# The first query block's projection and rotation moved from the head of the attention phase into the last chunk of the expert phase

## What was changed

A set of tiles and semaphores (`Opening`) is created ahead of both phases and lives through both. `w_qkv`, the cosine and sine tables and two column blocks of the normalised input are loaded in chunk 1 of the expert phase. In the last chunk, after the `up` products of groups 3 to 6, TensorE projects one quarter each of block 0's queries and keys into `p_m`; VectorE reads them at units 5, 7, 9 and 11; SyncE issues the swap, and GpSimd adds. The keys' tile takes the place of `x_all`'s blocks, four blocks further back, and four tiles of the gates share memory with `raw_sin`. The attention phase begins with the scores of block 0. Its remaining constants are issued by two engines: five by SyncE and seven by ScalarE, and the projections of block 1 are read by VectorE between the steps of the position tables..

```diff
+Opening = namedtuple("Opening", "joint wqkv cos sin xT raw raw_sin rot wqkv_loaded angles xT_loaded rot_loaded "
+                     "filled read ropeq ropek")
...
+    return Opening(
+        joint=sb("joint", [P, BLOCKS + QB, D]), wqkv=sb("wqkv", [D, 3 * H * HD]), cos=sb("cos", [P, L]), sin=sb("sin", [P, L]),
+        xT=sb("a_xT", [P, QB, P]), raw=sb("raw", [P, PAIRS, P]), raw_sin=sb("raw_sin", [P, 2, 2, PAIRS // 2, P]),
+        rot=sb("rot", [P, 2, 2, PAIRS // 2, P]), wqkv_loaded=sem("wqkv_loaded"), angles=sem("angles"),
+        xT_loaded=[sem(f"xT_loaded{i}") for i in range(QB)], rot_loaded=[sem(f"rot_loaded{i}") for i in range(2)],
+        filled=sem("o_filled"), read=sem("o_read"), ropeq=sem("ropeq"), ropek=sem("ropek"))
...
-        x_all = sb("x_all", [P, BLOCKS, D])
+        x_all = o.joint[:, QB:, :]
+        kk = o.joint[:, 0:BLOCKS, :].rearrange("p (k b) n -> p k (b n)", b=QB)
+        late = o.raw_sin[:].rearrange("p a b c n -> p (a b c n)")
+        ex, prob, t1, first = (late[:, k * G * E:(k + 1) * G * E].rearrange("p (g e) -> p g e", e=E) for k in range(4))
...
+            def load_opening():
+                sp.dma_start(o.wqkv[:], w_qkv).then_inc(o.wqkv_loaded, 16)
+                sp.dma_start(o.cos[:], c["c_cos"]).then_inc(o.angles, 16)
+                sp.dma_start(o.sin[:], c["c_sin"]).then_inc(o.angles, 16)
+                sp.wait_ge(xT_stored, 16 * 3)
+                for i in range(2):
+                    sp.dma_start(o.xT[:, i, :], xnT_dram[0, :, i * P:(i + 1) * P]).then_inc(o.xT_loaded[i], 16)
+
+            def rotate(half):
+                sp.wait_ge(o.read, 2 * half + 2)
+                for h in range(4):
+                    to, fr = h * 32, (h ^ 1) * 32
+                    sp.dma_start(o.rot[to:to + 32, half], o.raw_sin[fr:fr + 32, half]).then_inc(o.rot_loaded[half], 16)
...
+                    if n == 1 and g == 4:
+                        load_opening()
...
+            for half in range(2):
+                rotate(half)
...
+            for half in range(2):
+                four = slice(4 * half, 4 * half + 4)
+                pool.wait_ge(o.rot_loaded[half], 64)
+                nc.gpsimd.tensor_tensor(o.raw[:, four], o.raw[:, four], o.rot[:, half, 0], ALU.add).then_inc(o.ropeq, 1)
+                nc.gpsimd.tensor_tensor(kk[:, four, 0:P], kk[:, four, 0:P], o.rot[:, half, 1], ALU.add).then_inc(o.ropek, 1)
...
+            def queries_or_keys(j, unit):
+                if unit == 0:
+                    dve.wait_ge(o.angles, 32)
+                    dve.wait_ge(x_biased, CHUNKS)
+                dve.wait_ge(o.filled, unit + 1)
+                r = slice((j % 2) * 4, (j % 2) * 4 + 4)
+                to = kk[:, r, 0:P] if j // 2 else o.raw[:, r, :]
+                table = lambda t: t[:, 0:P].unsqueeze(1).broadcast_to([P, PAIRS // 2, P])
+                four = p_m[:].rearrange("p (c n) -> p c n", n=P)
+                nc.vector.tensor_tensor(to, four, table(o.cos), ALU.mult)
+                nc.vector.tensor_tensor(o.raw_sin[:, j % 2, j // 2], four, table(o.sin), ALU.mult).then_inc(o.read, 1)
...
+                if n == CHUNKS - 1 and u in (5, 7, 9, 11):
+                    queries_or_keys(QK[(u - 5) // 2], (u - 5) // 2)
...
+            def queries_or_keys(j, unit):
+                if unit:
+                    pe.wait_ge(o.read, unit)
+                else:
+                    pe.wait_ge(tr_ready, SP * CHUNKS)
+                    pe.wait_ge(o.wqkv_loaded, 16)
+                    pe.wait_ge(o.xT_loaded[0], 16)
+                for i in range(4):
+                    m = 4 * j + i
+                    last_mm = nc.tensor.matmul(p_m[:, i * P:(i + 1) * P], o.wqkv[:, m * P:(m + 1) * P], o.xT[:, 0, :],
+                                               start=True, stop=True)
+                last_mm.then_inc(o.filled, 1)
...
+                if n == CHUNKS - 1 and 3 <= g < 7:
+                    queries_or_keys(QK[g - 3], g - 3)
...
-        kk = sb("kk", [P, PAIRS, L])
-        raw = sb("raw", [P, PAIRS, P])
-        raw_sin = sb("raw_sin", [P, 2, 2, PAIRS // 2, P])
-        rot = sb("rot", [P, 2, 2, PAIRS // 2, P])
-        xT = sb("a_xT", [P, QB, P])
+        kk = o.joint[:, 0:BLOCKS, :].rearrange("p (k b) n -> p k (b n)", b=QB)
+        wqkv, cos, sin, xT, raw, raw_sin, rot = o.wqkv, o.cos, o.sin, o.xT, o.raw, o.raw_sin, o.rot
+        xT_loaded, rot_loaded, ropeq, ropek = o.xT_loaded, o.rot_loaded, o.ropeq, o.ropek
...
-            for j in QK:
-                gap_bank((0, -2, "qk", j, 0))
...
-            sp.dma_start(wqkv[:], w_qkv).then_inc(wqkv_loaded, 16)
-            sp.dma_start(xT[:, 0, :], xnT_dram[0, :, 0:P]).then_inc(xT_loaded[0], 16)
-            sp.dma_start(xT[:, 1, :], xnT_dram[0, :, P:2 * P]).then_inc(xT_loaded[1], 16)
-            sp.dma_start(cos[:], c["c_cos"]).then_inc(angles, 16)
-            sp.dma_start(sin[:], c["c_sin"]).then_inc(angles, 16)
-            sp.dma_start(dist, c["c_dist"]).then_inc(ker_consts, 16)
-            sp.dma_start(mask, c["c_mask"]).then_inc(ker_consts, 16)
             by_head = lambda v: v.unsqueeze(0).broadcast_to([TQ, H, 1])
             sp.dma_start(cols[:, 0:1], by_head(log_p)).then_inc(ker_consts, 16)
             sp.dma_start(cols[:, 1:2], by_head(log_a)).then_inc(ker_consts, 16)
+            sp.dma_start(dist, c["c_dist"]).then_inc(ker_consts, 16)
             sp.dma_start(cols[:, 2:3], by_head(b2.rearrange("(n a) -> n a", a=1))).then_inc(ker_consts, 16)
-            sp.dma_start(cols[:, 3:4], b1.rearrange("(n a) -> n a", a=1).unsqueeze(0).broadcast_to([HALF, C, 1]))\
-                .then_inc(consts, 16)
-            sp.dma_start(ident[:], c["c_ident"]).then_inc(consts, 16)
+            sp.dma_start(mask, c["c_mask"]).then_inc(ker_consts, 16)
...
-            for half in range(2):
-                wait_read(at(0, -2, "qk", 2 + half))
-                rotate(half)
-            sp.dma_start(pair[:], c["c_pair"]).then_inc(consts, 16)
-            for kind in range(2):
-                sp.dma_start(w_rep[:, C * kind:C * (kind + 1)],
-                             w1[H * kind:H * (kind + 1), :].unsqueeze(0).broadcast_to([P // H, H, C])).then_inc(consts, 16)
-            sp.dma_start(w_rep[:, 2 * C:], w2.unsqueeze(0).broadcast_to([P // C, C, H])).then_inc(consts, 16)
-            sp.dma_start(wo[:], w_o.rearrange("(c k) n -> k c n", k=P)).then_inc(consts, 16)
...
-            rope(0, 0, 0)
-            rope(0, 0, 1)
...
+            act.dma_start(cols[:, 3:4], b1.rearrange("(n a) -> n a", a=1).unsqueeze(0).broadcast_to([HALF, C, 1]))\
+                .then_inc(consts, 16)
+            act.dma_start(pair[:], c["c_pair"]).then_inc(consts, 16)
+            for kind in range(2):
+                act.dma_start(w_rep[:, C * kind:C * (kind + 1)],
+                              w1[H * kind:H * (kind + 1), :].unsqueeze(0).broadcast_to([P // H, H, C])).then_inc(consts, 16)
+            act.dma_start(w_rep[:, 2 * C:], w2.unsqueeze(0).broadcast_to([P // C, C, H])).then_inc(consts, 16)
+            act.dma_start(ident[:], c["c_ident"]).then_inc(consts, 16)
+            act.dma_start(wo[:], w_o.rearrange("(c k) n -> k c n", k=P)).then_inc(consts, 16)
...
-            dve.wait_ge(angles, 32)
-            for j in QK:
-                qk_read(at(0, -2, "qk", j), j, 0, 0)
+            def key_of(j):
+                qk_read(at(0, -1, "qk", j), j, 0, 1)
+
+            for j in range(N_PAIRS[0]):
+                score_read([at(0, -1, "sc", j, r) for r in range(2)], j, 0, 0)
             dve.wait_ge(ker_consts, 16 * N_KER)
             nc.vector.scalar_tensor_tensor(out=cols[:, 4:6], in0=cols[:, 0:2], scalar=-1.0, in1=cols[:, 0:2],
                                            op0=ALU.mult, op1=ALU.max).then_inc(sp_abs, 1)
+            key_of(QK[0])
             dve.wait_ge(sp_ln, 1)
             nc.vector.scalar_tensor_tensor(out=cols[:, 10:12], in0=cols[:, 0:2], scalar=0.0, in1=cols[:, 8:10],
                                            op0=ALU.max, op1=ALU.add).then_inc(sp_sum, 1)
+            key_of(QK[1])
             dve.wait_ge(ker_ln, 1)
             nc.vector.tensor_scalar(ker, ker, cols[:, 10:11], -1.0, ALU.mult, ALU.mult).then_inc(ker_ready, 1)
+            key_of(QK[2])
             dve.wait_ge(ker_ready, 1)
             nc.vector.scalar_tensor_tensor(out=ker_mask[:].rearrange("p c n -> p (c n)"), in0=ker, scalar=cols[:, 2:3],
                                            in1=mask, op0=ALU.add, op1=ALU.add).then_inc(tables, 1)
-
+            key_of(QK[3])
             dve.wait_ge(pr_zeroed, 1)
-
-            for j in range(N_PAIRS[0]):
-                score_read([at(0, -1, "sc", j, r) for r in range(2)], j, 0, 0)
-            for j in QK:
-                qk_read(at(0, -1, "qk", j), j, 0, 1)
...
-            pe.wait_ge(wqkv_loaded, 16)
...
-            for j in QK:
-                qk_unit(at(0, -2, "qk", j), j, 0, 0)
```

(60 more changed lines are left out.)

## The program it belongs to

```python
def _attn(x, w_qkv, w_o, log_p, log_a, w1, b1, w2, b2):      # x normalised, 8 x 512 x 128, 16 heads of 64
    q, k, v = split_heads(x @ w_qkv)
    q, k = _apply_rope(q, cos, sin), _apply_rope(k, cos, sin)   # x * cos + rotate_half(x) * sin
    scores = einsum('bhid,bhjd->bhij', q, k) / sqrt(64)
    kerple = -softplus(log_p) * log1p(softplus(log_a) * dist)
    hdn = gelu(concat([scores_t, kerple_t]) @ w1 + b1)          # over the heads, per pair (i, j)
    scores = where(causal, scores + kerple + (hdn @ w2 + b2), -inf)
    return (softmax(scores) @ v) @ w_o

def _ffn(x, Wm, bm, emb, W1, b1, W2, b2, Wo, bo):             # 8 slots of 16 features, 16 experts, 2 chosen
    t = (x @ Wm + bm).reshape(-1, 16)
    w = softmax(t @ emb); topw, topi = top_k(w, 2)
    eo = gelu(t @ W1[e] + b1[e]) @ W2[e] + b2[e]                # all experts e
    return (eo[topi] * topw).sum(experts).reshape(rows, 128) @ Wo + bo

xn = layernorm(x)
return x + _attn(xn, ...) + _ffn(xn, ...)
```

## Where the time went without the edit

| | |
|---|---|
| time, median of 3 runs | 1781.38 us (1780.41 to 1785.11) |
| the profiled execution | time 1782.46 us, span 1780.7 us |
| PE busy / DVE / ACT / POOL | 1591.1 us (89%) / 1147.4 (64%) / 1058.5 (59%) / 519.2 (29%) |
| mean granted TensorE clock | 0.964 of full |
| PE busy from 410 to 420 us | 5.65 of 10 us |
| PE busy from 420 to 450 us | 7.88 of 30 us |
| PE busy from 450 to 460 us | 8.40 of 10 us |
| DMA share in 420 to 425, 425 to 430, 430 to 435 us | 0.55, 1.00, 0.49 |

### Its profile

The page is one execution under the profiler, slowest core; times in us unless marked ns, Lnnn a source line. Parts: engine busy times, 40 slices in busy tenths (PEclk is TensorE's granted clock), DMA queues, the critical chain, the costliest instruction groups (busy, mean ns, idle before and its releaser), DMA issues.

```text
span 1780.7 us, 56223 instructions
## 1 busy us (share of the span) xinstructions
PE 1591.1 (89%) x23504; PEld 914.1 (51%) x23504; DVE 1147.4 (64%) x2678; ACT 1058.5 (59%) x1953; POOL 519.2 (29%) x411
## 2 busy tenths in 40 slices
PE   4788889883699999999999999999999999999988
PEld 2233333222555575656556555755665575556545
DVE  5766666632467666767766776676667667666754
ACT  2688777872255655564655556555655656565654
POOL 1000000001242523432443435234324533342331
PEclk8899998997799999999999999999999999999999
DMA  3433332333466456545754564565456446645641
GB/s 87 137 110 108 110 106 100 106 101 118 124 176 201 129 152 211 158 142 151 222 147 119 171 209 121 158 214 161 127 170 216 131 124 203 195 114 158 205 120 33
DMA packets 235362, 260.26 MB, mean 146 GB/s; under 512 B 111976, under 2 KB 183272, under 8 KB 234984
## 3 DMA queue, kind: packets, MB, share of 16 engines
q1 hardware_dynamic: 231600, 256.14, 47.4%
q10 hardware_dynamic: 3512, 0.54, 0.2%
HBM read 130.52 MB, written 92.54 MB: 125 GB/s over the span
## 4 chain that ended last, share of the span: by engine, by line
PE 55%; ACT 10%; DVE 5%; issue 3%; POOL 1%; DMA 1%; SPq 0%; DVEq 0%; ACTq 0%; POOLq 0%
PE p_up L1475 15%; PE p_gap L1411 7%; PE p_gap L1388 6%; PE p_down L1454 6%; PE p_gap L1372 5%; PE p_gap L1429 4%; ACT hid L1199 4%; ACT pr L1188 3%; ACT L1199 3%; PE p_gap L1441 3%; PE p_gap L1486 2%; PE p_up L1388 2%; PE p_up L1429 2%; DVE pT L1278 1%; DVE std L1221 1%
## 5 line engine op out<-in xcount | busy, mean ns | idle before, releaser
L1199 ACT ACTIVATE hid<-p_up,cols 128x160 f32<-128x160 f32 (+31 forms) x512 | 330.6, 697 | 468.1 <-PE p_up L1475 467.3
L1164 POOL TENSOR_TENSOR pr<-xa,ker_mask 128x32 f32<-128x32 f32 (+31 forms) x256 | 332.4, 1315 | 495.1 <-DMA xa<-s_scratch 387.0
L378 ACT ACTIVATE e_hid<-p_hid,b1c 128x1024 f32<-128x1024 f32 x256 | 268.7, 1112 | 88.2 <-PE p_hid L662 87.5
L1188 ACT ACTIVATE pr<-pr,nmx 128x80 f32<-128x80 f32 (+31 forms) x512 | 256.3, 502 | 37.5 <-DVE nmx L1303 36.1
L1278 DVE COPY pT<-p_gap 128x512 f32<-128x512 f32 x298 | 201.0, 687 | 91.2 <-PE p_gap L1411 88.6
L1303 DVE CUSTOM_DVE_ANT_0 pr<-p_down,pr 128x80 f32<-128x80 f32 (+31 forms) x512 | 200.1, 428 | 78.7 <-PE p_down L1454 72.7
L1475 PE MATMUL p_up<-ker_rows,w_up 32*64 32x16 f32 (+31 forms) x4096 | 181.8, 408 | 38.3 <-ACT hid L1199 32.8
L1411 PE MATMUL p_gap<-a_ident,pr 128*128 128x128 f32 x1192 | 187.0, 287 | 9.2 <-ACT pr L1188 2.6
L1221 DVE TENSOR_SCALAR std<-p_gap 128x512 f32<-128x512 f32 (+1 forms) x242 | 145.0, 641 | 67.0 <-PE p_gap L1388 64.8
L1388 PE MATMUL p_gap<-kk,raw 64*128 64x512 f32 (+3 forms) x656 | 155.5, 503 | 24.6 <-POOL kk L1140 14.2
L1411 PEld LDWEIGHTS p_gap<-a_ident,pr 128*128 128x128 f32 x1192 | 131.8, 143 | 88.4 <-issue 38.0
(11 more groups left out here) (129 smaller groups left out, 1884.2 us busy)
## 6 DMA issues: line engine op xcount, KB each, us to landing
s_scratch<-std SPq DMA_DIRECT2D x112, 512.0 KB, 3.6
gs<-gT_scratch SPq DMA_DIRECT2D x128, 256.0 KB
rot<-raw_sin SPq DMA_DIRECT2D x256, 128.0 KB, 3.0
s_scratch<-std SPq DMA_DIRECT2D x64, 384.0 KB, 2.5
rsb<-r_scratch SPq DMA_DIRECT2D x128, 128.0 KB, 3.2
xa<-s_scratch SPq DMA_DIRECT2D x8, 512.0 KB, 5.2
xa<-s_scratch SPq DMA_DIRECT2D x8, 496.0 KB, 5.5
xa<-s_scratch SPq DMA_DIRECT2D x8, 480.0 KB, 5.6
```

Source lines behind the costliest of these rows:

```text
L378: nc.scalar.activation(hid[:, j % AB], p_hid[:, j % HB], ACT.Gelu, bias=b1c[:, ep:ep + 1])\
L1164: nc.gpsimd.tensor_tensor(pr[:, 2 * s:2 * s + 2, w], xa[:, s % RING, :, wx], ker_mask[:, :, wx], ALU.add)\
L1188: nc.scalar.activation(pr[:, t, keys(ib, t)], pr[:, t, keys(ib, t)], ACT.Exp, scale=-1.0, bias=nmx[:, t:t + 1], accum_out=sums[:, t:t + 1] ...
L1199: nc.scalar.activation(hid[:, t // 2 % 2, two, 0:n_keys], p_up[:, two, 0:n_keys], ACT.Gelu, bias=cols[:, 3:4]).then_inc(gelu_done, 1)
```

## Forecast, written ahead of the run

The prediction took the kernel around the change to be bound by a chain of waits, not by any engine's work. Its sum was 1781.4 - 23 + 2.5 = about 1760 us, between 1753 and 1769.

## Measured

The edit saved 1.5% of the run time.

The kernel after takes 1757.06 us (median of 4 runs, 1752.9 to 1758.45) against 1783.24 us before (median of 4 runs, 1780.41 to 1785.2: the three of the table above and one more). The ratio is 0.9851 with a 95% interval of 0.9827 to 0.9874: 1.5% or 26 us faster. The profiled execution after took 1758.45 us.

The account below looks back on a forecast made before the run.

Parts of the forecast that it names:

- the shorter opening: Start of attention: from its entry to block 1's last key read, 17.4 us instead of 40.6, 23 us saved.
- the work moved: Last chunk of the expert phase: the added projection units and early loads cost 2.5 us in the sum.
- block 1's scores and the steady steps follow from that last key read, so the end gains what it gains: After block 1's last key read in attention: scores and steady steps follow, so the end gains the 23 us saved there.
- the position tables become the longest branch, and scores, stores and loads are short of them: Attention's opening: table inputs land 8 us after entry, the table chain takes about 8, one last read 1.4; other branches shorter.
- ScalarE's list lands `wo` well inside: Attention's opening: ScalarE's own DMA list should land `wo` well inside the 17.4 us.
- four units cost 2.3 us in the last chunk: Last expert chunk: four projection units on TensorE add about 4 x 0.6 = 2.3 us, less at full clock.
- the early loads cost at most 0.5 us: Chunk 1 of the expert phase: loads run ahead of a ring four groups deep, costing 0.5 us at most.
- The strongest way to the other side: Whole body: denser work lowers TensorE's mean clock from 0.964 to 0.945, costing 31 us, about 1791 us; slower by over 0.3%: 0.02.

## Looking back

### Why the prediction was right, and where it was not

The forecast was 1760 us (1753 to 1769), and 1757.06 us was measured. Direction and size came from one step that held, the shorter opening. That the number came so close is in part luck: the opening gained 1.1 us more than the 23 forecast, the work moved was to cost 2.5 us (2.3 and up to 0.5 in the text) and cost nothing that shows, and the steady part gave 2.6 us back, for which no term stood.

**The main cause.** The opening of attention was a chain of waits, with the engines mostly idle: weights and inputs land, projection, reads, swap by DMA, additions, and only then the first scores. With projection, swap and additions done inside the expert phase, the first scores start 0.6 us after the entry instead of 26.9, and the scores of block 1, with which the steady steps begin, start 21.0 us after it instead of 45.1. With the projection, swap and additions put back at the head of attention, and VectorE's old order with them, but the early loads and split list kept, the kernel took 1775.48 us, 18.4 us more than after, and block 1's scores started 39.0 us after the entry. So the moved work with the new order carries 18.0 of the 24.1 us saved there, and the early loads with the split list 6.1 us.

The two parts of the 18.0 us were not run apart. The new order lets VectorE read the first scores ahead of the table steps and block 1's keys between them. An estimate from rows says what the move would give without it: the table inputs landed 9.1 us after the entry, the table steps took 6.7 us before, and from the first read of scores to the last key read it was 11.6 us before (449.99 to 461.56), 27.4 us in all. After it was 18.1 us, and 33.9 us with the work put back. By this estimate the early scores alone are worth some 6 us at this point, and the new order, which pays only once the scores come early, some 9 more. The row of before that shows the first read of scores:

```profile
449.99 1.29 DVE L1221 TENSOR_SCALAR std<-p_gap 128x512 f32<-128x512 f32 x2 [8.40 <-PE p_gap L1388]
```

**Step: from the entry to the last key read of block 1, the opening shrinks from 40.6 to 17.4 us.** Measured 18.1 us, and its terms held: inputs of the tables after 9.1 us, where 8 were estimated, then 7.8 us of table steps with key reads between them (427.52 to 435.33), where 8 were, and 1.2 us for the last read, where 1.4 were.

**Step: block 1's scores and the steady steps follow from that last key read, so the end gains what it gains.** Right in size, not in mechanism. The read gained 22.5 us and block 1's first scores 24.1 us, but they do not wait for the last read. They wait for the swap of the first half of block 1, which SyncE issues behind the second store of scores and the loads of `xa`, and for GpSimd's additions.

**Step: the position tables become the longest branch, and scores, stores and loads are short of them.** It held for the last key read. For what follows, the store's branch was as long. The tables were ready at 435.33 us, and the second store of scores landed at 431.46 us, sooner than they. But it took 6.00 us to land where the median over the stretch of the handover before was 2.6 us, and behind it stand the loads and the swap of block 1, issued from 432.45 us. VectorE's second read of block 1 (of its keys), which stands behind the first table steps, allowed that swap from 432.18 us. So store and table steps are a tie, 0.27 us apart. The constants' 1 MB of tables and 0.5 MB of `wo` were issued 3 to 5 us ahead of this store and are the likely reason for its 6.00 us; no run took them away. Moving seven constants back from ScalarE to SyncE made the second store's issue 1.0 us later and block 1's scores 0.8 us later, and left the time where it was (1755.61 us). The Trainium skill says in "DMA: Bandwidth & Descriptors", section "Issuing engines are not separate DMA queues", that all issuers share the same 16 DMA engines, and spreading DMAs over them saves issue time only. The trace agrees, with 1755.61 against 1757.06 us.

**Step: ScalarE's list lands `wo` well inside.** It held without mattering: GpSimd's products began at 431.80 us, 13.4 us after the entry, and the first `up` at 434.20. In the old opening the wait for `wo` did matter. With GpSimd's additions put ahead of it and nothing else changed, the kernel before had its last key read 4.7 us sooner and took 1779.89 us against 1783.71. With only the list split, it took 1780.80 us against 1783.00, within the noise.

**Step: four units cost 2.3 us in the last chunk.** Wrong: they cost nothing there. The idle 0.98 us ahead of the next `up` (waiting for a Gelu) takes the unit in nearly whole: groups kept their 5.0 us, ScalarE's Gelus following at 389.24, 394.23 and 399.23 us. The prediction costed the unit at 1.55 us from rows at a mixed clock, where it ran in 1.16 us. It also left out that the granted clock there might rise: between 396 and 401 us it was 0.66 before and 1.00 after. From the chunk's second merges to its last ones it took 32.8 to 35.9 us in the five profiles without units, and 30.1, 30.1 and 31.0 us in the three with them, one of which held units that nobody read. The Trainium skill, "TensorE: Matmul & The Clock Gate", Part 1, has the clock set by how busy the array has been recently. The trace agrees in part: before, TensorE was busy 3.5 of 5 us ahead of the fall, and with units 4.5 us or more from 391 to 401 us, where there was none; but after, a window of 3.0 us busy was not followed by a fall. What this effect is worth in the whole time is not shown. It is about 3 us in the profiles of the moved units. With the unread units alone the clock fell later, in the last merges, which took 5.58 us instead of 3.64, and the time was 1779.26 us (ratio 0.9990, 0.9965 to 1.0014). Nor does the entry show it, 418.44 us after and 420.96 before: over the profiles without units it lies between 415.73 and 424.12 us.

**Step: the early loads cost at most 0.5 us.** It cannot be told. The second merges of the last chunk started at 379.14 us after and 378.67 before, but over all profiles that point lies between 373.67 and 380.86 us.

**The strongest way to the other side,** a clock that falls over the whole body, did not happen. The mean granted clock was 0.967 after and 0.964 before.

### What to carry to other kernels

Measure an opening from the phase's entry to the point from which the steady work follows, not by what its engines do. Here a projection with its reads that ran 7.4 us (427.60 to 434.95) and additions of 5.1 us (four of 1.27) stood, with a swap by DMA between the pieces and VectorE's old order behind them, for 18 us of the path. In the phase before, in the slot where TensorE waits for ScalarE anyway, they cost nothing. Shortening one wait in such a chain (a split DMA list, additions that no longer wait for `wo`) gave 2.8 and 4.7 us of 40.6, as the next link was nearly as late. When an input comes earlier, look also at what stands ahead of its reader in the same engine's program: here VectorE's reads were moved ahead of the table steps. And once the opening is short, ask what else is in the DMA engines then: here it is the constants, which could also be loaded a phase earlier (not tried).

### What the runs showed that was not expected

- A stretch was shorter with more work on TensorE: groups of the last chunk stayed at 5.0 us and at clock 1.00 up to 401 us with the units, and slowed without them, at a clock of 0.66 to 0.78 between 396 and 401 us.
- The swap's 128 KB DMAs landed in 2.35 us when the constants had landed, and in 6.4 to 7.1 us while they were on the way; the 512 KB store of scores in 2.6 and 6.00 us.
- GpSimd and VectorE slow one another in some pairs of steps. VectorE's `ker_mask` step took 1.28 us alone and 2.16 us while GpSimd added (with the list split, or with the additions first), a step on 128 x 2 elements 0.80 instead of 0.16 us, and GpSimd's two `w_up` products 1.56 us beside the `ker_mask` step and 0.54 us alone.
